# Deformable convolution and expert block on 8 cores: the sampling stage written out in another order

## The chip, the cores and the metric

The kernel runs on all 8 cores of one Trainium2 chip, four cores on each of its two dies. Every core takes one of the 8 images of the batch and runs the same program; the cores exchange nothing. The time of a run is that of the slowest core, in microseconds (us) on the device. A core has five engines that run beside one another and meet at semaphores: TensorE (PE, matrix products into the eight PSUM banks), VectorE (DVE), ScalarE (ACT), GpSimd (POOL, which works in SBUF only here) and SyncE (SP, which issues loads and stores).

## The reference

One image is 64 channels of 16 x 16 positions. It goes through a deformable 3 x 3 convolution with 8 groups of 8 channels, and then, token by token, through 16 small experts of which the two best count.

```python
x = x + conv(_ln_c(x))                       # layer norm over the channels
off  = conv2d(x, w_off,  b_off)              # per group, tap and position: a shift in y and one in x
attn = softmax(conv2d(x, w_attn, b_attn))    # per group and position, over the 9 taps
samp = bilinear_sample(x, base_y + off_y, base_x + off_x)
out  = einsum('bgnkhw,bgkhw,ognk->bohw', samp, attn, w_out) + b_out
...
t = t + experts(_ln_t(t))                    # top 2 of 16: (silu(x w1) * (x w2)) w3, weighted by the gate
```

## The kernel before

A core holds its 256 positions as two tiles of 128 tokens. Nine taps times two tiles make 18 **units**, and two units make a **group**, 0 to 8. Sampling is done by products: for each token a weight over a window of 4 rows x 16 columns (a row hat times a column hat) is laid out, transposed, and multiplied with the five row windows of the image; of the five results the right one is picked afterwards.

The front of the program loads the tokens, normalizes them (POOL gives the root), turns them over on PE, and runs two convolutions per tile: `conv_pos` (rows) and `conv_xl` (columns and attention logits). PE fills its idle time at the start with matmuls on a tile of zeros (`keep_warm`, L831). `copy_windows` (ACT, L769) brings the windows from a PSUM bank to SBUF, `copy_centres` (ACT, L775) the second tile's column positions `px`.

Then, for each group n:

- **Build n** (L275, function `build_weights`): 2 units x 8 group weights of 64, as one product of row factors and column hats. DVE does groups 0, 1, 3, 4, 6, with row factors in PSUM; POOL does 2, 5, 7, 8, with row factors in SBUF (`POOL_GROUPS`). There are four buffers `wgt`. The column hats come from `col_distances` (mostly POOL, L343) and two ACT steps (`abs_columns` L752, `hat_columns` L760); the row factors from `row_weights` on DVE (L467).
- **Transposes n** (PE, L897): four for each of the two units, into PSUM banks 2 and 3 in turn; **evacuations** (ACT, L725) bring each unit to one of three buffers `wgt_t`. An evacuation waits until the products of three units earlier are done.
- **Products n** (PE, L914): 16 for each unit, against the windows.
- **First window n** (ACT, L717) and **picks n** (DVE, L522): copy the first window's result, then four predicated copies, one after the other, that overwrite what lies in a later window. Products n+2 use the same banks and wait for picks n.

PE's order is: transposes 0, products 0, transposes 1 and 2, products 1, transposes 3, products 2, transposes 4 and so on. After products 5 and 6 the first tile's tail stands between them: `tail_transposes(0)` (L928), `tail_last(0)` (L938) and `tail_conv(0)` (L948, the output convolution); then `residual_norm` on DVE (L532 to L546), `y_transpose(0)` (L954) between products 7 and 8, the gate (L960), and the experts: `hidden` (L979 on PE, silu L816 on ACT, product L641 on DVE), `expert_out` (L993) and the weighted sum (L660). The second tile's tail runs among the first tile's experts.

All orders are written out by hand, engine by engine; an engine takes its instructions strictly in that order, and a wait holds up everything behind it. The bank of the window product is `WIN_BANK` 3, which is also the second transpose bank: so the transposes of unit 1 wait until `copy_windows` is done (`s_win`). `WROW_PIECES` says for which units one `row_weights` instruction makes the row factors.

Of the kernel before, what the change touches and what calls it, by code (L numbers as in the profile page):

```python
# [24 lines left out]
P = 128  # L25
# [23 lines left out]
WARM = (20, 5)  # L49
WGT_BUFS = 4  # L50

# [7 lines left out]
WROW_PIECES = ((0, 2), (2, 4), (4, 6), (6, 9), (9, 10), (10, 12), (12, 14), (14, 18))  # L59
POOL_GROUPS = (2, 5, 7, 8)  # L60
# [31 lines left out]
def block_kernel(nc, x_tokens, w_pos, w_xl, positions, small, w_out, gate, gate_bias, w1, w2, w3, out):  # L92
    with ExitStack() as ctx:
# [55 lines left out]
        wgt_t = [sb(f"wgt_t{i}", [P, PAIRS, P]) for i in range(3)]  # L149
# [33 lines left out]
        POS_BANKS, XL_BANKS, IMG_BANK, WIN_BANK = (0, 6), (1, 7), 2, 3  # L183
# [106 lines left out]
        def group_units(n):  # L290
            return (2 * n, 2 * n + 1)
# [18 lines left out]
        def _(pool):  # L310
# [64 lines left out]
            col_distances(1, 0)  # L375
            build(2)
            col_distances(1, 1)
# [11 lines left out]
        def _(dve):  # L389
# [82 lines left out]
            def soft(j, step):  # L472
# [19 lines left out]
                if step == "ashare":  # L492
                    dve.wait_ge(done, SOFT["arec"])
                    if j == 1:
                        dve.wait_ge(s_wrow, 4)
                    nc.vector.tensor_tensor(ashare, aexp[j], arec[:, j].unsqueeze(1).broadcast_to([P, KK, G]),
                                            ALU.mult).then_inc(done, 1)
# [97 lines left out]
            rows("b", "beyond")  # L595
# [3 lines left out]
            for step in ("count", "trow", "drow"):  # L599
                rows("b", step)  # L600
# [7 lines left out]
            build(1, group_units(1))  # L608
            for step in ("beyond", "count", "trow", "drow"):
                rows("c", step)  # L610
            row_weights(3)
# [3 lines left out]
            build(3, group_units(3))  # L615
            for step in ("asum", "arec", "ashare"):
                soft(1, step)
            for piece in range(4, len(WROW_PIECES)):
                row_weights(piece)
            pick(1)  # L620
            build(4, (8,))
            build(4, (9,))
            pick(2)
            pick(3)
            build(6, group_units(6))
# [58 lines left out]
        def _(act):  # L684
            act.dma_start(wp[:], w_pos).then_inc(s_wp, 16)
            act.dma_start(img_c[C:C + GRID, :], positions).then_inc(s_grid, 16)
            act.dma_start(cst[:], small).then_inc(s_cst, 16)

# [32 lines left out]
            def evacuate(u):  # L721
                act.wait_ge(s_tr, u + 1)
                if u >= 3:
                    act.wait_ge(s_mm, u - 2)
                nc.scalar.activation(wgt_t[u % 3][:], banks[:, TR_BANK + u % 2, :]  # L725
                                     .rearrange("p (a t) -> p a t", a=PAIRS), ACT.Copy).then_inc(s_ev, 1)
# [52 lines left out]
            hat_columns(0, 0)  # L779
            row_weights("b")  # L780
            abs_columns(0, 1)
            hat_columns(0, 1)
            evacuate(0)
            copy_windows()
            evacuate(1)
            copy_centres()
            abs_columns(0, 2)
            hat_columns(0, 2)
            first_window(0)
            evacuate(2)  # L790
            evacuate(3)
            row_weights("c")
            exponentials(1)
            for n in range(1, GROUPS):
                if n + 1 < GROUPS:
                    evacuate(2 * n + 2)
                    evacuate(2 * n + 3)
                first_window(n)
                if n < 4:
                    abs_columns(1, n - 1)  # L800
                    hat_columns(1, n - 1)
# [5 lines left out]
                if n == 6:  # L807
                    tail_last(0)
# [18 lines left out]
        def _(pe):  # L827
# [55 lines left out]
            conv_xl(1)  # L883

            def transposes(u):
# [5 lines left out]
                if u == 1:  # L891
                    pe.wait_ge(s_win, 2)
# [8 lines left out]
            def window_products(n):  # L901
                if n == 1:
                    pe.wait_ge(s_rows["c"], ROWS_OF["drow"])
                    pe.wait_ge(s_soft[1], SOFT["ash"])
                    pe.wait_ge(s_px, 2)
                if n >= 2:
                    pe.wait_ge(s_pick, (WINS - 1) * (n - 1))
                for u in group_units(n):
                    pe.wait_ge(s_ev, u + 1)
                    bank = MM_BANK + 2 * (n % 2) + u % 2  # L910
                    for a in range(PAIRS):
                        slots = banks[:, bank, 2 * SLOT * a:2 * SLOT * (a + 1)].rearrange("p (e x) -> p e x", e=2)
                        for half in HALVES:
                            last = nc.tensor.matmul(slots[half, :, 0:CW], wgt_t[u % 3][:, a, half], win[:, a],  # L914
# [84 lines left out]
            transposes(1)  # L999
            for n in range(GROUPS):  # L1000
# [86 lines left out]
```

## Time and profile before

| | |
|---|---|
| timed runs, slowest core, us | median 64.37 of 3 (64.34 to 64.52) |
| profiled execution, us | 64.19 |
| span of its slowest core, first to last instruction, us | 62.1 (core 3; all cores 61.5 to 62.1) |
| PE busy in the span | 50.1 us (81%) |
| VectorE busy | 45.7 us (74%) |
| ScalarE busy | 30.1 us (49%) |
| GpSimd busy | 17.6 us (28%) |

The profile covers one execution and shows the slowest core unless a core is named. The execution's own time is 2.09 us longer than the span: that part lies outside the first and the last instruction. Times in rows count from the span's start. In a row of the timeline the bracket says how long the engine was idle before it and what released it.

### The profile page before, as it was taken

What the parts mean: (1) busy time and instruction counts of PE and PEld (TensorE: products, weight loads), DVE (VectorE), ACT (ScalarE), POOL (GpSimd) and SP (SyncE); (2) the same over time, 40 slices, a digit from 0 to 9 for tenths busy, and PEclk for the clock granted to TensorE, in tenths of its full rate; (3) what the DMA queues carried; (4) which work ended last, traced back from release to release, by engine and by line L of the source; (5) the groups of instructions that cost most, each with busy time, mean ns of one, the idle gap of its engine ahead of it and who ended that gap; (6) DMA issues with size and microseconds to landing.
All of it is one profiled execution on the core that took longest, in us unless ns stands there. A gap on an engine that the chain in (4) does not pass through costs nothing.

```text
span 62.1 us, 2057 instructions; the slowest of 8 cores (61.5 to 62.1 us)
## 1 busy us (share of the span) xinstructions
PE 50.1 (81%) x803; PEld 42.6 (68%) x803; DVE 45.7 (74%) x173; ACT 30.1 (49%) x67; POOL 17.6 (28%) x30
## 2 busy tenths in 40 slices
PE   3996999526997999996999699999965997959400
PEld 2664899304985887885898588896944986849300
DVE  4544789989959799569534474789977499998870
ACT  0520306793929999799975536138031333032000
POOL 5119105600699109409950012030011003000000
PEclk9999999997569999999999999999999999999999
DMA  0792399893000000000000000000000000000000
GB/s 0 171 154 89 63 253 222 173 309 116 1 5 0 11 0 0 0 0 16 0 0 0 0 11 0 0 0 0 11 0 0 0 0 11 5 21 0 0 0 21
DMA packets 1553, 2.58 MB, mean 42 GB/s; under 512 B 772, under 2 KB 1160, under 8 KB 1416
## 3 DMA queue, kind: packets, MB, share of 16 engines
q1 hardware_dynamic: 1248, 2.25, 15.6%
q10 hardware_dynamic: 296, 0.21, 1.3%
q8 instruction: 6, 0.10, 0.6%
q14 instruction: 3, 0.02, 0.1%
HBM read 2.39 MB, written 0.07 MB: 40 GB/s over the span
## 4 chain that ended last, share of the span: by engine, by line
PE 43%; DVE 28%; issue 11%; ACT 11%; POOL 4%; POOLq 0%; DVEq 0%; ACTq 0%
PE banks L914 16%; PE banks L897 13%; DVE acc L660 6%; PE banks L979 5%; DVE hid L641 5%; ACT wgt_t L725 4%; ACT silu L816 3%; DVE wgt L275 2%; DVE samp L522 2%; PE banks L858 1%; PE banks L948 1%; POOL rstd L331 1%; PE banks L993 1%; DVE hrow L443 1%; DVE beyond L431 1%
## 5 line engine op out<-in xcount | busy, mean ns | idle before, releaser
L522 DVE COPY_PREDICATED samp<-beyond,banks 128x128 f32<-128x128 uint32 x36 | 10.9, 302 | 6.2 <-ACT samp L717 5.3
L897 PE MATMUL banks<-ident,wgt 128*128 128x128 f32 x72 | 10.6, 289 | 3.4 <-ACT win L769 1.7
L914 PE MATMUL banks<-win,wgt_t 128*64 128x80 f32 x288 | 13.0, 248 | 0.0
L725 ACT ACTIVATE wgt_t<-banks 128x512 f32<-128x512 f32 x18 | 10.6, 592 | 5.1 <-PE banks L897 3.1
L914 PEld LDWEIGHTS banks<-win,wgt_t 128*64 128x64 f32 x288 | 11.5, 147 | 1.6 <-issue 1.0
L897 PEld LDWEIGHTS banks<-ident,wgt 128*128 128x128 f32 x72 | 8.0, 145 | 5.1 <-DVE wgt L275 2.1
L816 ACT ACTIVATE silu<-banks 128x512 f32<-128x512 f32 x8 | 4.8, 598 | 10.2 <-PE banks L979 10.2
L275 POOL TENSOR_TENSOR wgt<-wrow,hcol 128x1024 f32<-128x1024 f32 x4 | 7.7, 1929 | 5.3 <-ACT hcol L760 5.3
L979 PE MATMUL banks<-y_ch,w12s 64*128 64x128 f32 x128 | 9.0, 283 | 0.1
L979 PEld LDWEIGHTS banks<-y_ch,w12s 64*128 64x128 f32 x128 | 7.7, 187 | 0.6 <-issue 0.2
L993 PE MATMUL banks<-w3s,hid 128*64 128x64 f32 x128 | 5.5, 228 | 1.9 <-DVE hid L641 1.9
L343 POOL TENSOR_TENSOR hcol<-px,cst 128x384 f32<-128x384 f32 (+1 forms) x5 | 4.3, 882 | 7.9 <-ACT px L775 4.3
L993 PEld LDWEIGHTS banks<-w3s,hid 128*64 128x64 f32 x128 | 4.4, 137 | 3.0 <-DVE hid L641 2.6
L641 DVE TENSOR_TENSOR hid<-silu,banks 128x512 f32<-128x512 f32 x8 | 5.5, 683 | 1.2 <-ACT silu L816 1.2
L275 DVE TENSOR_TENSOR wgt<-banks,hcol 128x512 f32<-128x512 f32 (+1 forms) x7 | 6.2, 915 | 0.1
L660 DVE SCALAR_TENSOR_TENSOR acc<-banks,disp,acc 128x64 f32<-128x64 f32 x28 | 6.1, 276 | 0.0
L831 PE MATMUL banks<-warm 128*128 128x256 bf16 x25 | 4.8, 368 | 1.1 <-DVE warm L390 1.1
L831 PEld LDWEIGHTS banks<-warm 128*128 128x128 bf16 x25 | 3.2, 133 | 2.2 <-DVE warm L390 1.1
L752 ACT ACTIVATE hcol<-hcol 128x384 f32<-128x384 f32 (+2 forms) x6 | 3.1, 517 | 2.9 <-DVE hcol L504 2.9
L364 POOL TENSOR_TENSOR rstd<-var_eps,minus_half 128x1 f32<-128x1 f32 x2 | 1.1, 550 | 10.3 <-DVE var_eps L542 10.3
L717 ACT ACTIVATE samp<-banks 128x128 f32<-128x128 f32 x9 | 2.5, 278 | 1.6 <-PE banks L914 1.6
L370 POOL TENSOR_TENSOR gexp<-euler,gdif 128x1 f32<-128x1 f32 x2 | 1.1, 547 | 7.6 <-DVE gdif L565 7.6
(100 smaller groups left out, 57.7 us busy)
## 6 DMA issues: line engine op xcount, KB each, us to landing
w12s<-in_w SPq DMA_DIRECT2D x2, 512.0 KB, 6.3
w3s<-in_w SPq DMA_DIRECT2D x1, 512.0 KB, 9.0
wxl<-in_w_xl SPq DMA_DIRECT2D x1, 360.0 KB, 4.6
wp<-in_w_pos ACTq DMA_DIRECT2D x1, 180.0 KB, 3.0
wo<-in_w_out SPq DMA_DIRECT2D x1, 160.0 KB, 6.9
x_tok<-in_x SPq DMA_DIRECT2D x1, 64.0 KB, 2.8
out_tokens<-result SPq DMA_DIRECT2D x2, 32.0 KB, 1.5
cst<-in_small ACTq DMA_DIRECT2D x1, 20.0 KB, 4.2
```

The source lines that it names most:

```text
L275: return eng.tensor_tensor(wgt[n % WGT_BUFS][:, lo:hi], row_factors(units[0], units[-1] + 1).unsqueeze(3).broadcast_to(shape), hcol[:, s, ...
L343: nc.gpsimd.tensor_tensor(hcol[:, SAMPLES * j + lo:SAMPLES * j + hi, :], px[:, j, lo:hi].unsqueeze(2).broadcast_to(shape), col_no.unsqueez ...
L522: nc.vector.copy_predicated(samp[:, 2 * n:2 * n + 2].rearrange("p u g c -> p (u g) c"), past[:, 2 * G * n:2 * G * (n + 1), v - 1].unsqueez ...
L641: nc.vector.tensor_tensor(hid[q % 2][:], silu[q % 2][:], banks[:, H2_BANK + q % 2, :], ALU.mult).then_inc(s_hid, 1)
L660: nc.vector.scalar_tensor_tensor(acc[:, j, e % 2], src, disp[:, j, e:e + 1], x1[:, j] if e == 0 else acc[:, j, e % 2], ALU.mult, ALU.add). ...
L725: nc.scalar.activation(wgt_t[u % 3][:], banks[:, TR_BANK + u % 2, :] .rearrange("p (a t) -> p a t", a=PAIRS), ACT.Copy).then_inc(s_ev, 1)
L816: nc.scalar.activation(silu[q % 2][:], banks[:, H1_BANK + q % 2, :], ACT.Silu).then_inc(s_silu, 1)
L831: nc.tensor.matmul(banks[:, MM_BANK, 0:2 * P], warm[:, 0:P], warm[:, 0:2 * P], start=True, stop=True)
L897: last = nc.tensor.transpose(banks[:, TR_BANK + u % 2, P * a:P * (a + 1)], wgt[n % WGT_BUFS][:, g:g + 2].rearrange("p g r w -> p (g r w)") ...
L914: last = nc.tensor.matmul(slots[half, :, 0:CW], wgt_t[u % 3][:, a, half], win[:, a], start=True, stop=True)
L979: last = nc.tensor.matmul(banks[:, bank + q % 2, P * i:P * (i + 1)], w12[rows, e, :], y_ch[rows, j], start=True, stop=True)
L993: last = nc.tensor.matmul(banks[half, EO_BANK + q % 2, C * i:C * (i + 1)], hid[q % 2][:, tokens], w3s[:, QUAD * (q % QUADS) + i, :], start ...
```

## The change

Some parts move between engines, others only in the order in which an engine takes them.

- ACT issues the load of the row weights `wp` last of its three loads, not first.
- `copy_windows` moves up on ACT, to just behind the first column hats, and `WIN_BANK` is 5 instead of 3. The wait for it moves from unit 1's transposes to products 0. `copy_centres` moves up, in front of the first evacuation. The second tile's first column hats are split around first window 0.
- POOL builds group 3 as well as 2 (DVE no longer does), and makes one more `col_distances` ahead of group 2. The row factors for unit 8 get a piece of their own, since units 6 and 7 now need theirs in SBUF.
- DVE: `beyond` of chunk b moves behind the first columns; builds 4 and 6 stand in front of picks 1 and 2.
- Evacuations have four buffers in place of three, and wait for the products of four units earlier.
- On ACT `tail_last(0)` stands between the two evacuations of group 7, not behind first window 6.
- PE gets four fill matmuls behind the last front convolution and four behind unit 1's transposes.

```diff
-WARM = (20, 5)
+WARM = (20, 5, 4, 4)
 WGT_BUFS = 4
+EVAC_BUFS = 4
...
-WROW_PIECES = ((0, 2), (2, 4), (4, 6), (6, 9), (9, 10), (10, 12), (12, 14), (14, 18))
-POOL_GROUPS = (2, 5, 7, 8)
+WROW_PIECES = ((0, 2), (2, 4), (4, 6), (6, 8), (8, 9), (9, 10), (10, 12), (12, 14), (14, 18))
+POOL_GROUPS = (2, 3, 5, 7, 8)
...
-        wgt_t = [sb(f"wgt_t{i}", [P, PAIRS, P]) for i in range(3)]
+        wgt_t = [sb(f"wgt_t{i}", [P, PAIRS, P]) for i in range(EVAC_BUFS)]
...
-        POS_BANKS, XL_BANKS, IMG_BANK, WIN_BANK = (0, 6), (1, 7), 2, 3
+        POS_BANKS, XL_BANKS, IMG_BANK, WIN_BANK = (0, 6), (1, 7), 2, 5
...
             col_distances(1, 0)
+            col_distances(1, 1)
             build(2)
-            col_distances(1, 1)
+            build(3)
             col_distances(1, 2)
             build(5)
...
-            rows("b", "beyond")
             first_columns()
             soft(0, "amax")
             soft(0, "ash")
-            for step in ("count", "trow", "drow"):
+            for step in ("beyond", "count", "trow", "drow"):
                 rows("b", step)
...
             build(1, group_units(1))
+            row_weights(3)
+            row_weights(4)
             for step in ("beyond", "count", "trow", "drow"):
                 rows("c", step)
-            row_weights(3)
             soft(1, "amax")
             soft(1, "ash")
             pick(0)
-            build(3, group_units(3))
             for step in ("asum", "arec", "ashare"):
                 soft(1, step)
-            for piece in range(4, len(WROW_PIECES)):
+            for piece in range(5, len(WROW_PIECES)):
                 row_weights(piece)
-            pick(1)
             build(4, (8,))
             build(4, (9,))
+            pick(1)
+            build(6, group_units(6))
             pick(2)
             pick(3)
-            build(6, group_units(6))
             pick(4)
...
-            act.dma_start(wp[:], w_pos).then_inc(s_wp, 16)
             act.dma_start(img_c[C:C + GRID, :], positions).then_inc(s_grid, 16)
             act.dma_start(cst[:], small).then_inc(s_cst, 16)
+            act.dma_start(wp[:], w_pos).then_inc(s_wp, 16)
...
-                if u >= 3:
-                    act.wait_ge(s_mm, u - 2)
-                nc.scalar.activation(wgt_t[u % 3][:], banks[:, TR_BANK + u % 2, :]
+                if u >= EVAC_BUFS:
+                    act.wait_ge(s_mm, u - EVAC_BUFS + 1)
+                nc.scalar.activation(wgt_t[u % EVAC_BUFS][:], banks[:, TR_BANK + u % 2, :]
...
             hat_columns(0, 0)
+            copy_windows()
             row_weights("b")
             abs_columns(0, 1)
             hat_columns(0, 1)
+            copy_centres()
             evacuate(0)
-            copy_windows()
             evacuate(1)
-            copy_centres()
             abs_columns(0, 2)
             hat_columns(0, 2)
+            abs_columns(1, 0)
             first_window(0)
             evacuate(2)
             evacuate(3)
+            hat_columns(1, 0)
...
                     evacuate(2 * n + 2)
+                    if n == 6:
+                        tail_last(0)
                     evacuate(2 * n + 3)
                 first_window(n)
-                if n < 4:
-                    abs_columns(1, n - 1)
-                    hat_columns(1, n - 1)
+                if n < 3:
+                    abs_columns(1, n)
+                    hat_columns(1, n)
...
-                if n == 6:
-                    tail_last(0)
...
             conv_xl(1)
+            keep_warm(WARM[2])
...
-                if u == 1:
-                    pe.wait_ge(s_win, 2)
...
             def window_products(n):
+                if n == 0:
+                    pe.wait_ge(s_win, 2)
...
             transposes(1)
+            keep_warm(WARM[3])
```

ACT before, from the first column hats to first window 0 (`win` is `copy_windows`, `wgt_t` an evacuation, `px` is `copy_centres`):

```order
L760 ACTIVATE hcol<-hcol 128x256
L707 ACTIVATE hrow<-hrow 128x224
L709 ACTIVATE hrow<-hrow 128x224
L752 ACTIVATE hcol<-hcol 128x512
L760 ACTIVATE hcol<-hcol 128x512
L725 ACTIVATE wgt_t0<-banks 128x512
L769 ACTIVATE win<-banks 64x4x40 x2
L725 ACTIVATE wgt_t1<-banks 128x512
L775 ACTIVATE px<-banks 128x72
L752 ACTIVATE hcol<-hcol 128x384
L760 ACTIVATE hcol<-hcol 128x384
L717 ACTIVATE samp<-banks 128x128
```

ACT of the changed program, from the same place:

```order
L761 ACTIVATE hcol<-hcol 128x256
L770 ACTIVATE win<-banks 64x4x40 x2
L708 ACTIVATE hrow<-hrow 128x224
L710 ACTIVATE hrow<-hrow 128x224
L753 ACTIVATE hcol<-hcol 128x512
L761 ACTIVATE hcol<-hcol 128x512
L776 ACTIVATE px<-banks 128x72
L726 ACTIVATE wgt_t0<-banks 128x512
L726 ACTIVATE wgt_t1<-banks 128x512
L753 ACTIVATE hcol<-hcol 128x384
L761 ACTIVATE hcol<-hcol 128x384
L753 ACTIVATE hcol<-hcol 128x384
```

The window copies moved up past five instructions, the copy of the centres past three, and both evacuations now stand together.

POOL before, from its first column distances (`wgt2` is group 2's buffer, `wgt1` group 5's, `wgt3` group 7's):

```order
L343 TENSOR_TENSOR hcol<-px,cst 128x512
L343 TENSOR_TENSOR hcol<-px,cst 128x384 x2
L275 TENSOR_TENSOR wgt2<-wrow,hcol 128x1024
L343 TENSOR_TENSOR hcol<-px,cst 128x384 x2
L275 TENSOR_TENSOR wgt1<-wrow,hcol 128x1024
L357 TENSOR_TENSOR samp<-samp,arec 128x128
L275 TENSOR_TENSOR wgt3<-wrow,hcol 128x1024
```

POOL of the changed program, from the same place (the first `wgt3` is now group 3's buffer):

```order
L344 TENSOR_TENSOR hcol<-px,cst 128x512
L344 TENSOR_TENSOR hcol<-px,cst 128x384 x3
L276 TENSOR_TENSOR wgt2<-wrow,hcol 128x1024
L276 TENSOR_TENSOR wgt3<-wrow,hcol 128x1024
L344 TENSOR_TENSOR hcol<-px,cst 128x384
L276 TENSOR_TENSOR wgt1<-wrow,hcol 128x1024
L358 TENSOR_TENSOR samp<-samp,arec 128x128
```

Of the three distances of 384 columns ahead of build 2, the last two are the second tile's; it was one before. Build 3 follows build 2 directly.

DVE before, from build 3 (behind picks 0) to build 6 (`wgt0` is group 4's buffer, the `x4` and `x8` are four predicated copies for each group):

```order
L275 TENSOR_TENSOR wgt3<-banks,hcol 128x1024
L487 TENSOR_REDUCE asum<-banks 128x8
L491 RECIPROCAL arec<-asum 128x8
L496 TENSOR_TENSOR banks<-banks,arec 128x72
L467 SCALAR_TENSOR_TENSOR banks<-hrow,banks 128x32
L467 SCALAR_TENSOR_TENSOR wrow<-hrow,banks 128x64
L467 SCALAR_TENSOR_TENSOR banks<-hrow,banks 128x64
L467 SCALAR_TENSOR_TENSOR wrow<-hrow,banks 128x128
L522 COPY_PREDICATED samp<-beyond,banks 128x128 x4
L275 TENSOR_TENSOR wgt0<-banks,hcol 128x512 x2
L522 COPY_PREDICATED samp<-beyond,banks 128x128 x8
L275 TENSOR_TENSOR wgt2<-banks,hcol 128x1024
```

DVE of the changed program, from picks 0:

```order
L524 COPY_PREDICATED samp<-beyond,banks 128x128 x4
L489 TENSOR_REDUCE asum<-banks 128x8
L493 RECIPROCAL arec<-asum 128x8
L498 TENSOR_TENSOR banks<-banks,arec 128x72
L469 SCALAR_TENSOR_TENSOR banks<-hrow,banks 128x32
L469 SCALAR_TENSOR_TENSOR wrow<-hrow,banks 128x64
L469 SCALAR_TENSOR_TENSOR banks<-hrow,banks 128x64
L469 SCALAR_TENSOR_TENSOR wrow<-hrow,banks 128x128
L276 TENSOR_TENSOR wgt0<-banks,hcol 128x512 x2
L524 COPY_PREDICATED samp<-beyond,banks 128x128 x4
L276 TENSOR_TENSOR wgt2<-banks,hcol 128x1024
L524 COPY_PREDICATED samp<-beyond,banks 128x128 x20
```

Build 3 is gone from DVE, build 4 stands ahead of picks 1, and build 6 between picks 1 and picks 2.

## Rows read from the trace of the kernel before

**Rows 1.** The page's chain that ended last, its shares by engine.
```profile
PE 43%; DVE 28%; issue 11%; ACT 11%; POOL 4%; POOLq 0%; DVEq 0%; ACTq 0%
```

**Rows 2.** Cores: span and mean granted clock of two of them.
```profile
core 1: 62.0 us, clock 0.997
...
core 3: 62.1 us, clock 0.973
```

**Rows 3.** PE, core 3: start, length, instructions, idle time before and its releaser.
```profile
5.96 0.71 PE L831 MATMUL banks<-warm 128*128 128x256 bf16 x5
...
14.51 0.76 PE L897 MATMUL banks<-ident,wgt 128*128 128x128 f32 x4 [1.72 <-ACT win L769]
15.21 2.40 PE L914 MATMUL banks<-win,wgt_t 128*64 128x80 f32 x32
...
19.31 1.12 PE L897 MATMUL banks<-ident,wgt 128*128 128x128 f32 x8 [0.34 <-ACT wgt_t L725]
...
21.62 1.09 PE L897 MATMUL banks<-ident,wgt 128*128 128x128 f32 x8
...
29.35 1.09 PE L897 MATMUL banks<-ident,wgt 128*128 128x128 f32 x8 [0.56 <-DVE wgt L275]
...
33.20 1.33 PE L914 MATMUL banks<-win,wgt_t 128*64 128x80 f32 x32
35.06 0.80 PE L948 MATMUL banks<-wo,samp_t 128*64 128x64 f32 x20 [0.53 <-ACT samp_t L735]
...
38.07 0.33 PE L954 MATMUL banks<-ident,y_tok 128*128 128x128 f32 x1
```

**Rows 4.** ACT, core 3: evacuation 0, the window copies, the copy of the centres.
```profile
13.27 0.60 ACT L725 ACTIVATE wgt_t<-banks 128x512 f32<-128x512 f32 x1
13.76 0.61 ACT L769 ACTIVATE win<-banks 64x160 f32<-64x160 f32 x2
...
15.81 0.23 ACT L775 ACTIVATE px<-banks 128x72 f32<-128x72 f32 x1
```

**Rows 5.** POOL, core 3: distances and build 2.
```profile
16.11 0.84 POOL L343 TENSOR_TENSOR hcol<-px,cst 128x384 f32<-128x384 f32 x1 [4.27 <-ACT px L775]
16.91 1.93 POOL L275 TENSOR_TENSOR wgt<-wrow,hcol 128x1024 f32<-128x1024 f32 x1
```

**Rows 6.** Stretches of cores 3 and 1: busy by engine, granted clock, DMA share, GB/s.
```profile
15.00:18.00 3.00, 3.00 (x36) 2.62 (x35) 2.23 (x9) 1.93 (x5) 1.89 (x2) 0.50 0.02 4
...
15.00:20.00 5.00, 3.88 (x51) 3.24 (x52) 4.76 (x13) 3.91 (x11) 3.57 (x4) 1.00 0.02 4
```

**Rows 7.** Core 1: evacuation 0 on ACT, products 6 on PE.
```profile
13.72 0.60 ACT L725 ACTIVATE wgt_t<-banks 128x512 f32<-128x512 f32 x1
...
33.07 1.33 PE L914 MATMUL banks<-win,wgt_t 128*64 128x80 f32 x32
```

**Rows 8.** DVE, core 3: picks 0, the row factors' start, picks 1, build 6.
```profile
17.97 1.31 DVE L522 COPY_PREDICATED samp<-beyond,banks 128x128 f32<-128x128 uint32 x4 [0.63 <-ACT samp L717]
...
20.62 0.23 DVE L487 TENSOR_REDUCE asum<-banks 128x8 f32<-128x72 f32 x1 [0.22 <-ACT banks L700]
...
22.05 1.31 DVE L522 COPY_PREDICATED samp<-beyond,banks 128x128 f32<-128x128 uint32 x4
...
28.07 1.23 DVE L275 TENSOR_TENSOR wgt<-banks,hcol 128x1024 f32<-128x1024 f32 x1
```

**Rows 9.** DMA issues of the page: kilobytes, us from issue to landing.
```profile
w3s<-in_w SPq DMA_DIRECT2D x1, 512.0 KB, 9.0
...
wp<-in_w_pos ACTq DMA_DIRECT2D x1, 180.0 KB, 3.0
...
x_tok<-in_x SPq DMA_DIRECT2D x1, 64.0 KB, 2.8
out_tokens<-result SPq DMA_DIRECT2D x2, 32.0 KB, 1.5
```

**Rows 10.** ACT's queue, core 3: start and length of the last of its three issues.
```profile
1.78 0.35 ACTq L687 DMA_DIRECT2D cst<-in_small  x1
```

More of the change, by code:

```diff
@@ L494, in soft @@
                     if j == 1:
-                        dve.wait_ge(s_wrow, 4)
+                        dve.wait_ge(s_wrow, 5)
                     nc.vector.tensor_tensor(ashare, aexp[j], arec[:, j].unsqueeze(1).broadcast_to([P, KK, G]),
@@ L913, in window_products @@
                         for half in HALVES:
-                            last = nc.tensor.matmul(slots[half, :, 0:CW], wgt_t[u % 3][:, a, half], win[:, a],
+                            last = nc.tensor.matmul(slots[half, :, 0:CW], wgt_t[u % EVAC_BUFS][:, a, half], win[:, a],
                                                     start=True, stop=True)
```

## The prediction

> **What bounds the kernel now.** I read the chain that ended last first: 43% of the span lies on PE, 28% on DVE, 11% on ACT and 4% on POOL [rows 1]; the reader is to see that no single engine sets the time and that the order of work has to be followed through. The sampling stage runs from about 12 to 40 us. Next, PE's timeline on core 3, the page's core [rows 3]. It shows two regimes. Before 19.31 PE mostly waits: unit 1's transposes stand 1.72 us for the window copies, and transposes 2 come last at 19.31. From there on PE is nearly closed: a group's transposes and products take 21.62 - 19.31 = 2.31 us, and the waits still visible are 0.34, 0.56 (for build 6) and 0.53 us (for the last evacuation of the tail). So the time is: when transposes 2 start, plus PE's own work, plus these holes. For the start I went back by releasers: transposes 2 need build 2, POOL's row at 16.91, which follows one distance of 0.84 us released by the copy of the centres [rows 5], and ACT takes that copy only at 15.81, behind both evacuations and the window copies [rows 4].
>
> The cores' view and the stretches add one thing [rows 2, 6]. Core 3 had the half clock (granted share 0.50, the 1.2 GHz level) from 15 to 18 us, after PE had mostly waited; there products 0 took 2.40 us, where products 6 take 1.33 [rows 3]. Core 1 stayed at 1.00 and is still only 0.1 us shorter, since its front is later: evacuation 0 at 13.72 against 13.27 [rows 4, 7]. Whatever gives the clock back helps core 3, not core 1, and the slowest core sets the time.
>
> **The change, part by part.** Times are core 3's unless said.
>
> *The copies on ACT, and POOL's order.* The copy of the centres now stands where evacuation 0 began, at 13.27. It ends at 13.50 instead of 15.81 + 0.23 = 16.04. POOL starts 0.07 us behind it, as it did (16.04 to 16.11). It makes two distances now, 0.80 us apart (16.91 - 16.11), so build 2 begins at 13.57 + 1.60 = 15.17, ends 1.93 later at 17.10 [rows 5], and transposes 2 start at 17.15 with the 0.05 us that a semaphore takes. That is 2.16 us before 19.31. Is PE free by then? The 1.72 us wait for the windows goes, evacuation 0 moves to 13.38 and evacuation 1 follows it, so products 0 run from about 14.0 to 15.4 at the full clock and transposes 1, about 1.05 us, end at 16.4: PE then waits some 0.7 us for POOL. What is late next is POOL, no longer the windows. The window copies cost 0.61 us [rows 4] and move ahead of the row hats of chunk b; I take nothing, because the first columns are also computed earlier on DVE and ACT waits for the row distances there anyway. The bounds are 0 and the whole 0.61.
>
> *PE from there.* Four pairs (transposes 2 and products 1, to transposes 5 and products 4) at 2.31 us are 9.24. From transposes 6 to products 6 lie 33.20 - 29.35 = 3.85 us, and products 6 take 1.33 [rows 3]. Together 14.42 us without a hole, so products 6 end at 17.15 + 14.42 = 31.57 instead of 33.20 + 1.33 = 34.53: 2.96 us earlier. On core 1 all is 0.45 later (17.60 + 14.42 = 32.02), against 33.07 + 1.33 = 34.40: 2.38 us earlier. The holes close because the fourth buffer lets an evacuation run one unit further ahead, because build 3 leaves DVE, and because build 6 stands two groups earlier.
>
> *Does DVE keep up?* Builds 4 and 6 now stand in front of picks 1 and 2, and products 3 and 4 wait for those picks. DVE was free at 17.97 - 0.63 = 17.34. One small row product more puts picks 0 at about 17.5, 1.31 us long. The sum of the exponentials to the row factors took 22.05 - 20.62 = 1.43, build 4 takes about as much as build 6, 1.23, and picks 1 take 1.31 [rows 8]: 17.5 + 1.31 + 1.43 + 1.23 + 1.31 = 22.8. Products 3 are due at 17.15 + 2 x 2.31 + 1.05 = 22.8. Picks 2 would end at 25.3 by whole durations, products 4 are due at 25.1. That is level, so I take a wait of 0, with 0.8 as the upper end: about the 0.56 of build 6 today [rows 3] and a little. Build 3 on POOL follows build 2 and ends near 19.0, before transposes 3 at 19.5; if POOL ran 0.5 us later, PE would see it.
>
> *The tail.* `tail_last(0)` moves up on ACT, and the 0.53 us ahead of the output convolution go [rows 3]. They bring nothing: from the end of products 6 at 34.53 to the y transpose at 38.07 are 3.54 us, and that chain runs over picks 6, the residual norm and POOL's root, all behind products 6. PE's own work in between is about 3.1 us, so the hole comes back in front of the y transpose. Behind it nothing changes.
>
> *The fills and the loads.* A fill matmul takes 0.71 / 5 = 0.14 us [rows 3], four take 0.57. Both sets stand where PE would wait (for build 0, and for evacuation 0): nothing, and up to 0.57 each if the cover were gone. `wp` is issued where `cst` was, at 1.78 [rows 10]; with its 3.0 us it lands near 4.8 [rows 9], and the first convolution starts at 5.96 + 0.71 = 6.67. In exchange the tokens have less beside them on the way: 64 KB took 2.8 us to land, 32 KB at the quiet end 1.5 [rows 9]. The Trainium skill ("DMA: Bandwidth & Descriptors", section "Queues, rings and completion order") says that each DMA engine takes turns, packet by packet, between the queues that have work for it; by that rule the tokens on SP's queue would gain from a `wp` that comes later on ACT's, as I assume below, and without the rule this term would be 0. I take 0.15 us, with 0 and 0.4 as bounds, for PE's 20 fills at the start, 0.14 us or more each, have to end first in any case.
>
> *Sum.* The slowest core is then core 1: 62.0 - 2.38 - 0.15 = 59.47 us. The profiled execution lies 64.19 - 62.1 = 2.09 above its span: 61.56. The median of the runs is 64.37 - 64.19 = 0.18 above that execution: 61.7.
>
> **The rivals.**
>
> *DVE becomes the bound.* Picks 1 and 2 end later than 22.8 and 25.1, for instance because ACT reaches the second exponential late. For it: the level sum above. Against it: my durations are whole, while instructions overlap a little. Price 0.2 to 0.8, time about 62.2.
>
> *The clock falls elsewhere.* Three us at 0.50 cost 1.5 us of PE's work, half of it covered while PE waits for POOL, none of it later: 62.5 to 63.2. For it: core 3 fell after such a stretch. Against it: with the fills PE has no long wait left between 6 and 31 us.
>
> *Picks and POOL's builds get in each other's way.* If picks 0 had to wait for build 3 they would end at 19.0 + 1.31 = 20.3 instead of 18.8, and the picks behind would hold products 3 for about 1.4 us: 63.1. Against it: picks 0 at 17.97 took 1.31 beside build 2 (16.91 to 18.84), and picks 1 took the same 1.31 later [rows 5, 8]. The Trainium skill has the mechanism: in "SBUF — State Buffer", section "Who interferes with whom", a DVE instruction with two SBUF inputs contends with a GpSimd instruction that reads SBUF, and the second one blocks. Whether a predicated copy with its mask in SBUF and its data in PSUM counts, the rows above answer with no.
>
> *The copies do not come earlier.* If ACT reached the centres only at 15.81, build 2 would end 0.80 later than now, at 19.64, and transposes 2 start at 19.7. On core 1 products 6 would then end at 19.7 + 0.45 + 14.42 = 34.57, against 34.40: the closed holes would pay for the distance, and the time would stay at about 64.4. Against it: only three ACT instructions of known length stand ahead of that copy behind the row hats.
>
> *Slower: `wp` lands late.* It now goes out last and beside the column weights. Every us beyond 6.67 costs a us, and from 6.67 + (64.37 - 61.7) = 9.3 on, 7.5 us after its issue, the kernel is slower than before. At the 9.0 us that `w3s` took [rows 9] it would land at 10.8 and the time would be 65.8. Against it: those 9.0 us were queued behind megabytes that are issued later here too.
>
> **How the numbers follow.** The forecast 61.7, with 61.2 to 62.0 of its own, gets 0.70; DVE as the bound 0.13; the clock 0.06; the ports 0.02; copies not earlier 0.04; `wp` 0.03; 0.02 stays for what I have not seen. The range runs from 60.9 (core 1's front 0.4 earlier and 0.4 of small overlaps) to 62.9, which takes in DVE and most of the clock's case. What a measurement can tell from no change is about 0.3%, 0.2 us: faster 0.92, the same 0.03 (part of the copies' case), slower 0.05 (`wp` and the unseen).
>
> **What would show it.** Right: the centres' copy near 13.3, build 2 ending near 17.1, transposes 2 near 17.2 on core 3's scale; no hole over 0.2 us from there to the output convolution; a wait of about 0.5 us in front of the first y transpose; a granted clock of 1.00 on all cores. Wrong: products 3 or 4 released by the picks (DVE bounds), a stretch at 0.50, build 3 over 2 us long, or a first convolution that waits for `wp`.

## The result and the profile after

The changed kernel took 61.42 us (median of 4 executions, 61.36 to 61.59), the kernel before 64.36 beside it; the ratio is 0.9552, with a 95% interval of 0.9514 to 0.959. The forecast was 61.7 us, with a range of 60.9 to 62.9. The profiled execution took 61.59 us, 2.09 more than its span of 59.5, as before.

The ratios of the changed versions leave out executions that lie far above the fastest of their kernel or have one die behind the other: two of six without the short fills (62.3 and 62.4 us, each with two cores at a mean clock of 0.96), two of six with 14 fills at the start, the profiled one among them, and one of seven with both copies late.

The page's chain that ended last, shares by engine; it answers to [rows 1].

```profile
PE 34%; DVE 31%; DMA 9%; POOL 7%; issue 6%; ACT 6%; ACTq 1%; POOLq 0%
```

PE's share fell from 43% to 34% and ACT's from 11% to 6%. New in it are 9% of DMA, which is the load of `wp`. The cores' view, two of eight, answers to [rows 2]. Where a core's mean clock is under 1.00, the fall lies in its last two or three us: up to 57 us the granted clock is 1.00 on all eight cores.

```profile
core 1: 59.1 us, clock 0.990
...
core 3: 59.5 us, clock 1.000
```

PE's timeline on core 3, the slowest and the page's core: start, length, instructions, idle time before and its releaser. It answers to [rows 3].

```profile
5.72 0.82 PE L834 MATMUL banks<-warm 128*128 128x256 bf16 x5
7.23 0.60 PE L861 MATMUL banks<-wp,img_a 128*64 128x72 f32 x12 [0.68 <-DMA wp<-in_w_pos]
...
14.76 1.33 PE L918 MATMUL banks<-win,wgt_t 128*64 128x80 f32 x32 [0.31 <-ACT wgt_t L726]
16.02 1.09 PE L899 MATMUL banks<-ident,wgt 128*128 128x128 f32 x8
17.78 1.09 PE L899 MATMUL banks<-ident,wgt 128*128 128x128 f32 x8 [0.67 <-POOL wgt L276]
...
20.06 1.09 PE L899 MATMUL banks<-ident,wgt 128*128 128x128 f32 x8
...
23.36 1.33 PE L918 MATMUL banks<-win,wgt_t 128*64 128x80 f32 x32
...
26.90 1.09 PE L899 MATMUL banks<-ident,wgt 128*128 128x128 f32 x8
...
30.75 1.33 PE L918 MATMUL banks<-win,wgt_t 128*64 128x80 f32 x32
31.91 0.75 PE L952 MATMUL banks<-wo,samp_t 128*64 128x64 f32 x20
...
35.61 0.33 PE L958 MATMUL banks<-ident,y_tok 128*128 128x128 f32 x1 [0.67 <-DVE y_tok L548]
```

Three things are to be seen. Products 0 take 1.33 us, no longer 2.40. Transposes 2 start at 17.78 and not 19.31, and what they wait for is build 2 on POOL. From there to the output convolution no row has a bracket: a pair of transposes and products takes 20.06 - 17.78 = 2.28 us, and products 6 end at 30.75 + 1.33 = 32.08, where they ended at 34.53. Two rows speak against the forecast's working: the first convolution waits 0.68 us for `wp`, and it starts at 7.23 and not at 6.67.

ACT, core 3: the copy of the centres and evacuations 0 and 1 [rows 4]; then POOL: two distances, and builds 2 and 3 in one row [rows 5].

```profile
13.90 0.23 ACT L776 ACTIVATE px<-banks 128x72 f32<-128x72 f32 x1
14.03 1.08 ACT L726 ACTIVATE wgt_t<-banks 128x512 f32<-128x512 f32 x2
```

```profile
14.21 1.64 POOL L344 TENSOR_TENSOR hcol<-px,cst 128x384 f32<-128x384 f32 x2 [2.17 <-ACT px L776]
15.80 3.82 POOL L276 TENSOR_TENSOR wgt<-wrow,hcol 128x1024 f32<-128x1024 f32 x2
```

DVE, core 3: picks 0, picks 1, build 6, and picks 2 and 3 in one row [rows 8].

```profile
17.88 1.31 DVE L524 COPY_PREDICATED samp<-beyond,banks 128x128 f32<-128x128 uint32 x4
...
21.79 1.31 DVE L524 COPY_PREDICATED samp<-beyond,banks 128x128 f32<-128x128 uint32 x4
23.00 1.23 DVE L276 TENSOR_TENSOR wgt<-banks,hcol 128x1024 f32<-128x1024 f32 x1
24.15 2.53 DVE L524 COPY_PREDICATED samp<-beyond,banks 128x128 f32<-128x128 uint32 x8
```

Picks 1 end at 23.10, and products 3, which wait for them, start at 23.36: DVE is 0.26 us ahead of PE, no more. Stretches of core 3: length, busy time of PE, PE's weight loads, DVE, ACT and POOL, granted clock, DMA share, GB/s [rows 6].

```profile
15.00:18.00 3.00, 2.33 (x42) 2.00 (x38) 2.86 (x10) 2.91 (x8) 3.00 (x4) 1.00 0.35 118
...
20.00:28.00 8.00, 8.00 (x134) 7.00 (x132) 6.95 (x21) 6.84 (x16) 6.53 (x5) 1.00 0.02 4
```

The clock stays at 1.00 where it was 0.50, and PE is busy in all of the 8 us from 20 to 28. Last, the page's DMA issues: kilobytes, and us from issue to landing [rows 9].

```profile
wxl<-in_w_xl SPq DMA_DIRECT2D x1, 360.0 KB, 5.5
wp<-in_w_pos ACTq DMA_DIRECT2D x1, 180.0 KB, 5.5
...
x_tok<-in_x SPq DMA_DIRECT2D x1, 64.0 KB, 1.9
...
cst<-in_small ACTq DMA_DIRECT2D x1, 20.0 KB, 5.6
```

The two queues on core 3, start and length of an issue [rows 10]:

```profile
1.18 0.42 SPq L297 DMA_DIRECT2D wxl<-in_w_xl  x1
...
1.69 0.44 ACTq L688 DMA_DIRECT2D wp<-in_w_pos  x1
```

The tokens land 0.9 us sooner, but `wp` takes 5.5 us and not 3.0. It lands at 1.69 + 5.5 = 7.2, half a us behind `wxl` (1.18 + 5.5 = 6.7); `cst`, 20 KB and issued just before `wp` on the same queue, takes 5.6 us as well, where it took 4.2.

### The profile page after: what moved, and what is told of

It reads as the page before. It is cut to its first block, busy times and chain, and to the rows that moved or that the text cites. A ratio compares the mean times of both kernels' runs of the same rounds, so it can differ in the third digit from the quotient of the medians.

```text
span 59.5 us, 2074 instructions; the slowest of 8 cores (59.0 to 59.5 us)
## 1 busy us (share of the span) xinstructions
PE 49.4 (83%) x811; PEld 42.2 (71%) x811; DVE 44.4 (75%) x173; ACT 29.8 (50%) x67; POOL 19.5 (33%) x31
## 4 chain that ended last, share of the span: by engine, by line
PE 34%; DVE 31%; DMA 9%; POOL 7%; issue 6%; ACT 6%; ACTq 1%; POOLq 0%
PE banks L918 15%; PE banks L899 10%; DMA wp<-in_w_pos 9%; DVE acc L661 7%; DVE hid L642 5%; DVE samp L524 4%; PE banks L983 4%; POOL wgt L276 3%; ACT silu L819 2%; POOL rstd L365 2%; POOL hcol L344 2%; PE banks L861 1%; DVE y_tok L548 1%; PE banks L997 1%; PE banks L958 1%
## 5 line engine op out<-in xcount | busy, mean ns | idle before, releaser
L918 PE MATMUL banks<-win,wgt_t 128*64 128x80 f32 x288 | 12.0, 236 | 0.3 <-ACT wgt_t L726 0.3
L918 PEld LDWEIGHTS banks<-win,wgt_t 128*64 128x64 f32 x288 | 10.5, 137 | 1.8 <-issue 1.2
L899 PE MATMUL banks<-ident,wgt 128*128 128x128 f32 x72 | 9.9, 280 | 1.0 <-POOL wgt L276 0.7
L726 ACT ACTIVATE wgt_t<-banks 128x512 f32<-128x512 f32 x18 | 9.8, 590 | 1.2 <-PE banks L899 1.2
L276 POOL TENSOR_TENSOR wgt<-wrow,hcol 128x1024 f32<-128x1024 f32 x5 | 9.6, 1932 | 1.2 <-ACT hcol L761 1.1
L834 PE MATMUL banks<-warm 128*128 128x256 bf16 x33 | 6.5, 366 | 1.1 <-DVE warm L392 1.1
L834 PEld LDWEIGHTS banks<-warm 128*128 128x128 bf16 x33 | 4.2, 131 | 2.6 <-DVE warm L392 1.1
L276 DVE TENSOR_TENSOR wgt<-banks,hcol 128x512 f32<-128x512 f32 (+1 forms) x6 | 5.0, 864 | 0.1
```

What stands on the lines that cost most here:

```text
L276: return eng.tensor_tensor(wgt[n % WGT_BUFS][:, lo:hi], row_factors(units[0], units[-1] + 1).unsqueeze(3).broadcast_to(shape), hcol[:, s, ...
L726: nc.scalar.activation(wgt_t[u % EVAC_BUFS][:], banks[:, TR_BANK + u % 2, :] .rearrange("p (a t) -> p a t", a=PAIRS), ACT.Copy).then_inc(s ...
L834: nc.tensor.matmul(banks[:, MM_BANK, 0:2 * P], warm[:, 0:P], warm[:, 0:2 * P], start=True, stop=True)
L899: last = nc.tensor.transpose(banks[:, TR_BANK + u % 2, P * a:P * (a + 1)], wgt[n % WGT_BUFS][:, g:g + 2].rearrange("p g r w -> p (g r w)") ...
L918: last = nc.tensor.matmul(slots[half, :, 0:CW], wgt_t[u % EVAC_BUFS][:, a, half], win[:, a], start=True, stop=True)
```

## The experiments

Each kernel is the changed one with one edit, unless said; the name in brackets is that of the run. Ratios are to the kernel before, run beside each. The changed kernel's is 0.9552, and 1% of it is 0.64 us.

**Both copies late** (copies_late). On ACT the window copies stand behind evacuation 0 again and the centres' copy behind evacuation 1.

```diff
-copy_windows()
 row_weights("b") ...
-copy_centres()
 evacuate(0)
+copy_windows()
 evacuate(1)
+copy_centres()
```

> The changed kernel with one part undone: on ACT the window copies stand behind evacuation 0 and the copy of the centres behind evacuation 1 again. Theory A (the gain is the earlier start of transposes 2, set by the copy of the centres and POOL's build 2 behind it): the centres' copy moves by two evacuations and the window copies, some 1.0 to 1.6 us, PE's 0.7 us wait for build 2 grows by as much, all behind it shifts: 62.4 to 63.0 against 61.4. Rival B (the gain is PE without holes, the start matters little since PE waits for other things there): at most 0.3 us, 61.4 to 61.7.

Measured: 64.45 us, ratio 1.0044 (1.0024 to 1.0065). The price is larger than either theory gave: the whole gain is gone, with all other edits in place. PE's timeline on core 0, the slowest here, from transposes 2 on, and three of its stretches:

```profile
19.05 1.09 PE L899 MATMUL banks<-ident,wgt 128*128 128x128 f32 x8 [1.92 <-POOL wgt L276]
20.07 2.09 PE L918 MATMUL banks<-win,wgt_t 128*64 128x80 f32 x32
22.10 1.93 PE L899 MATMUL banks<-ident,wgt 128*128 128x128 f32 x8
```

```profile
18.00:20.00 2.00, 0.95 (x8) 0.86 (x8) 1.32 (x6) 1.58 (x6) 2.00 (x2) 1.00 0.00 0
20.00:21.00 1.00, 1.00 (x20) 0.93 (x20) 0.90 (x6) 0.83 (x2) 1.00 (x2) 0.72 0.05 16
21.00:22.00 1.00, 1.00 (x18) 0.92 (x14) 1.00 (x2) 0.00 (x0) 1.00 (x2) 0.50 0.00 0
```

PE waits 1.92 us for build 2, and behind the wait its granted clock falls to 0.50, the 1.2 GHz level: products 1 take 2.09 instead of 1.33, transposes 3 take 1.93 instead of 1.09. Seven of the eight cores show such a fall; core 3 waits the same 1.92 us, keeps 1.00 up to 58 us and has a span of 60.6 us, core 0 one of 62.3. That suggested two prices in one edit, which the next run separates. What the edit does not separate are the two copies. Products 0 wait 0.60 us for the window copies here, but that is covered, since PE is free again at 17.13 and then waits for build 2. On ACT, however, the centres' copy stands 1.62 us behind the start of evacuation 0 (15.18 and 13.56), and some 0.6 of that are the window copies ahead of it.

**Both copies late, and PE kept busy** (late_filled). As above, with 12 fill matmuls more on PE. The code counts units of half a group: its `transposes(2)` begins transposes 1, so the fills stand one step further ahead than the text on record says, behind products 0; the wait in front of transposes 2 shrinks all the same.

```diff
+keep_busy(12)
 transposes(2)
```

> The changed kernel with both copies late, as in copies_late (64.45 us), and 12 fill matmuls on PE in front of transposes 2, where PE waited 1.92 us for build 2 there. Theory A: copies_late lost about 1.1 us because transposes 2 start later, and the rest, about 1.9 us, because the granted clock fell to 0.50 behind that wait. Then the fills keep the clock at 1.00 on all cores, transposes 2 start where they did (18.2 to 19.1), products 1 take 1.33 again and not 2.1, and the time is 62.2 to 63.2 us. Theory B: the loss comes from the order alone (ACT and POOL late, their consumers behind them), the fall of the clock is covered by other waits: 64.0 us or more, with a clock of 1.00.

Measured: 62.85 us, ratio 0.9814 (0.9789 to 0.984). Theory A holds. PE on core 0 again:

```profile
15.60 1.48 PE L838 MATMUL banks<-warm 128*128 128x256 bf16 x12
...
18.62 1.09 PE L903 MATMUL banks<-ident,wgt 128*128 128x128 f32 x8 [0.66 <-POOL wgt L276]
19.64 1.33 PE L922 MATMUL banks<-win,wgt_t 128*64 128x80 f32 x32
```

The 1.92 us of waiting have become 12 fills and a wait of 0.66; transposes 2 start late as before, but products 1 take 1.33, and every core's mean clock is 0.984 or more. So of what the copies' place is worth, 1.0044 - 0.9814 = 2.3%, 1.5 us, is the clock, and 0.9814 - 0.9552 = 2.6%, 1.7 us, is the later start, each within some 0.3 us. Core 0's own rows agree on the start: from its first convolution to transposes 2 are 19.05 - 6.89 = 12.16 us in copies_late, 18.62 - 6.41 = 12.21 here, and 17.35 - 6.80 = 10.55 in the changed kernel. Useless work of 1.48 us, done while PE would have waited, bought 1.5 us.

**Three evacuation buffers** (bufs3).

```diff
-EVAC_BUFS = 4
+EVAC_BUFS = 3
```

> The changed kernel with three evacuation buffers instead of four. Theory A, as the prediction has it (the fourth buffer is among what closes PE's holes): an evacuation waits for the products of three units earlier again, holes of 0.1 to 0.3 us come back in some groups: 61.6 to 62.2. Rival B (with the builds early enough PE does not need the fourth buffer: unit u's buffer is free when products of unit u-3 end, one unit of 0.63 us before its transposes are evacuated): no change, 61.4 within 0.2.

Measured: 61.24 us, ratio 0.9533 (0.9513 to 0.9553). The fourth buffer brings nothing; PE has no hole without it either.

**Builds 4 and 6 behind the picks again** (picks_first).

```diff
+pick(1)
 build(4, ...)
-pick(1)
-build(6, group_units(6))
 ...
+build(6, group_units(6))
```

> The changed kernel with DVE's builds 4 and 6 behind picks 1 and picks 3 again. Theory A (the order on DVE closes holes: build 4 is due for transposes 4, and a pick in front of it costs up to 1.3 us of DVE): transposes 4 or 6 wait for the build, 0.5 to 1.0 us in all: 61.9 to 62.4. Rival B (DVE has slack now that build 3 has left it): within 0.2 of 61.4.

Measured: 62.26 us, ratio 0.9705 (0.9679 to 0.9731). PE on core 3, transposes 6:

```profile
27.35 1.09 PE L899 MATMUL banks<-ident,wgt 128*128 128x128 f32 x8 [0.57 <-DVE wgt L276]
```

The wait of before for build 6, 0.56 us [rows 3], is back. With smaller delays ahead of it the way from transposes 2 (17.22) to the end of products 6 (32.53) becomes 15.31 us, 1.01 more than the 14.30 of the changed kernel, and the ratio gives 1.5%, 1.0 us. This order is worth 1 us.

**Group 3 built on DVE again** (dve3).

```diff
-POOL_GROUPS = (2, 3, 5, 7, 8)
+POOL_GROUPS = (2, 5, 7, 8)
...
 build(2)
-build(3)
...
 pick(0)
+build(3, group_units(3))
```

> The changed kernel with group 3 built on DVE again, behind picks 0; the rest as changed. Theory A (build 3 on DVE delays builds 4, 6 and picks 1, 2 by 1.2 us, and DVE had no slack): PE waits 0.4 to 0.9 us in the groups 3 to 5: 61.8 to 62.3. Rival B (POOL has to do one build less, so builds 5, 7, 8 come earlier and this pays for it): within 0.2 of 61.4.

Measured: 62.13 us, ratio 0.9677 (0.966 to 0.9694). PE on core 3, transposes 3 and products 3:

```profile
19.99 1.09 PE L899 MATMUL banks<-ident,wgt 128*128 128x128 f32 x8 [0.23 <-DVE wgt L276]
...
23.82 1.33 PE L918 MATMUL banks<-win,wgt_t 128*64 128x80 f32 x32 [0.45 <-DVE samp L523]
```

The build holds PE by 0.23 us and pushes picks 1, which hold products 3 by 0.45. DVE's 0.26 us of slack in the changed kernel exist because this build left it; the move is worth 1.25%, 0.8 us.

**`wp` issued first of ACT's three loads, as before** (wp_first).

```diff
+act.dma_start(wp[:], w_pos)
 act.dma_start(img_c[...], positions)
 act.dma_start(cst[:], small)
-act.dma_start(wp[:], w_pos)
```

> The changed kernel with the row weights' load issued first of ACT's three again; the rest as changed. In the changed kernel the tokens landed 1.9 us after issue instead of 2.8, the row weights 5.5 instead of 3.0, and PE stood 0.68 us for the row weights ahead of the first convolution. Theory A (the new order of the loads gives with one hand and takes with the other: the front starts no earlier): within 0.3 of 61.4. Rival B (the late landing costs its 0.68 us on the slowest core): 60.7 to 61.0. Rival C (the earlier tokens are worth what the prediction gave them or more): 61.6 to 61.9.

Measured: 61.48 us, ratio 0.9551 (0.9512 to 0.959). The page's DMA issues:

```profile
wxl<-in_w_xl SPq DMA_DIRECT2D x1, 360.0 KB, 4.4
wp<-in_w_pos ACTq DMA_DIRECT2D x1, 180.0 KB, 2.9
...
x_tok<-in_x SPq DMA_DIRECT2D x1, 64.0 KB, 2.7
```

The tokens land 0.8 us later and `wp` 2.6 us sooner, both counted from their issues, and there is no difference in the end.

**Without the two sets of four fills** (no_fill).

```diff
-WARM = (20, 5, 4, 4)
+WARM = (20, 5, 0, 0)
```

> The changed kernel without the two sets of four fill matmuls. Theory A (the fills stand where PE waits and cost nothing; without them a core may fall to the half clock near 14 us as in the kernel before, and half of that is covered by PE's wait for build 2): 61.4 to 62.2, with a stretch at 0.50 on some cores. Rival B (the transposes and products now stand close enough to hold the clock by themselves): within 0.2 of 61.4, granted clock 1.00 in every stretch from 12 to 20 us.

Measured: 61.28 us, ratio 0.952 (0.9476 to 0.9564). The fills neither cost nor bring anything here: in the profiled execution PE then waits 0.90 and 0.76 us where they stood, and 0.67 for build 2 as before, with a granted clock of 1.00 from 10 to 20 us on every core. PE on core 3:

```profile
12.02 1.25 PE L899 MATMUL banks<-ident,wgt 128*128 128x128 f32 x8 [0.90 <-DVE wgt L276]
14.03 1.33 PE L918 MATMUL banks<-win,wgt_t 128*64 128x80 f32 x32 [0.76 <-ACT wgt_t L726]
15.29 1.09 PE L899 MATMUL banks<-ident,wgt 128*128 128x128 f32 x8
17.05 1.09 PE L899 MATMUL banks<-ident,wgt 128*128 128x128 f32 x8 [0.67 <-POOL wgt L276]
```

Whether they prevent what two of its six executions show, cores at a mean clock of 0.96, these few cannot settle; but in the 50 executions of this document that have 20 fills at the start and both sets, copies_late aside, no core is under 0.98.

**Build 2 ahead of the second distance on POOL** (pool_swap).

```diff
-col_distances(1, 1)
 build(2)
+col_distances(1, 1)
 build(3)
```

> The changed kernel with one more change: on POOL build 2 stands ahead of the second distance of the second tile instead of behind it. Theory A (POOL's chain sets the start of transposes 2, PE waits 0.67 us for it): build 2 ends 0.80 us earlier, PE follows by up to 0.67, less what DVE's picks then hold back: 60.7 to 61.2. Rival B (DVE's level chain of picks takes over at once): within 0.2 of 61.4.

Measured: 61.21 us, ratio 0.9501 (0.9462 to 0.954). PE on core 1, transposes 2:

```profile
17.17 1.12 PE L899 MATMUL banks<-ident,wgt 128*128 128x128 f32 x8 [0.34 <-ACT wgt_t L726]
```

The wait falls from 0.67 to 0.34, and ACT's evacuation ends it now, no longer POOL. A part is lost again behind it: from transposes 2 to the end of products 6 core 1 takes 14.49 us, in the changed kernel 14.30. The interval overlaps that of the changed kernel, so a gain is not shown.

**The last copy of the tail behind first window 6 again** (tail_late).

```diff
-if n == 6:
-    tail_last(0)
 evacuate(2 * n + 3)
 first_window(n)
+if n == 6:
+    tail_last(0)
```

> The changed kernel with the last copy of the first tile's tail behind first window 6 again. Theory A, as the prediction has it (a wait in front of the output convolution is paid back in front of the y transpose, because the residual norm waits for picks 6 anyway): a hole of about 0.5 us ahead of the output convolution, none ahead of the y transpose, time within 0.2 of 61.4. Rival B (the hole is on the path): 61.8 to 62.0.

Measured: 61.46 us, ratio 0.9555 (0.9518 to 0.9592). PE on core 1, the output convolution and the y transpose:

```profile
32.38 0.80 PE L952 MATMUL banks<-wo,samp_t 128*64 128x64 f32 x20 [0.53 <-ACT samp_t L736]
...
35.40 0.33 PE L958 MATMUL banks<-ident,y_tok 128*128 128x128 f32 x1
```

The hole of 0.53 us is back in its old place, and the 0.67 us in front of the y transpose are gone: the same wait, moved.

**`wp` on SP's queue, between the tokens and `wxl`** (wp_sp).

```diff
 sp.dma_start(x_tok[:], x_tokens)
+sp.dma_start(wp[:], w_pos)
 sp.dma_start(wxl[:], w_xl)
 ...
-act.dma_start(wp[:], w_pos)
```

> The changed kernel with the load of wp on SP's queue, between the tokens and wxl, and not on ACT's. Theory A: the position weights' landing holds the kernel on the cores that waited for it (0.68 to 1.10 us on four of eight, while the other four start at 6.8); in line behind the tokens wp lands near 4 us on all, the tokens still at about 1.9, the first convolution starts at 6.2 to 6.9 everywhere, and the time is 61.0 to 61.3. Theory B: PE's fills at the start end at 5.3 to 5.7 and set the front on the slowest core in any case, and wxl behind wp takes back the rest: 61.3 to 61.6, no change.

Measured: 61.09 us, ratio 0.9518 (0.9483 to 0.9553). `wp` lands 3.9 us after its issue and the tokens 1.9, as theory A said, and on no core does the first convolution wait for it: it starts between 5.79 and 6.93 us. But the late end of that, 6.84 on core 3 and 6.93 on core 5, the two slowest cores, is set by PE's fills, as theory B said. By ratio the gain is 0.2 us, and the interval overlaps: not shown.

**Two of these together** (swap_wp). Build 2 first on POOL, and `wp` on SP's queue.

> Both single gains that the traces point to in one kernel: POOL's build 2 ahead of the second distance (1,1) (pool_swap, 61.21) and wp on SP's queue behind the tokens (wp_sp). Theory A: the front and POOL's chain add up, the first convolution starts at 6.2 to 6.9 and transposes 2 wait 0.35 us or less: 60.7 to 61.1. Theory B: behind an earlier build 2 the picks on DVE bind, and an earlier front is what all engines share, so only the front's part counts: no less than pool_swap or wp_sp alone, 61.1 to 61.3.

Measured: 61.11 us, ratio 0.9532 (0.9506 to 0.9557). Not less than either alone. No version beats the changed kernel by more than the comparison resolves.

**That, with 14 fills at the start and not 20** (swap_wp14).

```diff
-WARM = (20, 5, 4, 4)
+WARM = (14, 5, 4, 4)
```

> swap_wp with 14 and not 20 fill matmuls at the start of PE's program, which end at 5.3 us in the changed kernel, while the tokens land at 1.9. Theory A: those fills hold the transposes of the tokens; with 14 these start 0.4 to 0.8 us earlier, so does everything behind them, and the time is 60.3 to 60.8. Theory B: the normalised tokens are ready only near 5 us, and PE's clock is not up by then with fewer fills, so the transposes and the convolutions run at half clock: no gain, 60.9 to 61.6.

Measured: 62.41 us, ratio 0.9701 (0.9654 to 0.9748), by the ratios 1.7% or 1.1 us above swap_wp: theory B, and worse than it said. PE on core 0, and then on core 2, of the same execution:

```profile
5.25 0.66 PE L841 MATMUL banks<-ident,xn 128*128 128x128 f32 x2 [1.02 <-DVE xn L409]
5.70 1.27 PE L834 MATMUL banks<-warm 128*128 128x256 bf16 x5
6.90 0.99 PE L861 MATMUL banks<-wp,img_a 128*64 128x72 f32 x12
...
5.24 0.49 PE L841 MATMUL banks<-ident,xn 128*128 128x128 f32 x2 [1.02 <-DVE xn L409]
5.57 0.71 PE L834 MATMUL banks<-warm 128*128 128x256 bf16 x5
6.29 0.60 PE L861 MATMUL banks<-wp,img_a 128*64 128x72 f32 x12
```

Both cores wait 1.02 us for the normalised tokens, but on core 0 the five fills behind take 1.27 us and the convolution step 0.99, on core 2 0.71 and 0.60. Cores 0, 1, 3, 5 and 6 go on slowly and have spans of 60.1 to 60.6 us; cores 2, 4 and 7 have 58.3 to 58.4. The other five executions show the same two groups of cores, 57.9 to 58.6 and 59.5 to 60.6 us. With 20 fills the five behind them take 0.71 to 1.27 us too (cores 6 and 4 of the changed kernel), but there the convolution step takes 0.60 on all eight cores. So cutting the 20 fills to 14 does not pay, though on the eight cores of the changed kernel PE does not wait for the tokens behind them.

## Why the prediction was right, and where not

*The copies and POOL's chain: right, step by step.* On core 3 everything lies 0.63 us later than forecast; 0.56 of that have one cause, below, and 0.07 are not traced. Against the copy of the centres (13.90), the first distance follows 0.31 us later (forecast 0.30), build 2 ends at 15.80 + 1.91 = 17.71, 3.81 later (forecast 3.83), and PE waits 0.67 us for it (forecast 0.7). copies_late shows that without this place the gain is gone. The window copies show no cost beyond those 0.07 us; I had taken nothing. The clock gave core 1 nothing, as I had it: that core had 1.00 up to 61 us in the kernel before and still went from 62.0 to 59.1 us. What I had not seen is that in the new order a late copy costs the clock on nearly every core (copies_late, late_filled), so that about half of its price there is a consequence of the wait and not the wait.

*PE without a hole: right in size, one of its three reasons wrong.* From transposes 2 to the end of products 6 are 32.08 - 17.78 = 14.30 us, forecast 14.42. Of the reasons named, build 6 further ahead (1.0 us, undone together with build 4) and build 3 off DVE (0.8 us) are shown; "the fourth buffer lets an evacuation run one unit further ahead" is wrong: without it nothing is lost.

*DVE level, a wait of 0: right.* The 22.8 at which picks 1 were to end, against transposes 2 at 17.15, is 5.65 us behind them; measured 23.10 - 17.78 = 5.32. The whole durations of the sum overstate by 0.3 us what overlaps a little, about the 0.26 us of slack. dve3 shows the rival's price: 0.8 us, the upper end of what I gave it.

*The ports: the rival stayed out.* Picks 0 took 1.31 us beside build 3, and builds 2 and 3 took 1.91 each. The Trainium skill ("SBUF — State Buffer", section "Who interferes with whom") has a DVE instruction with two SBUF inputs contend with GpSimd's reads; with a mask in SBUF and data in PSUM no such block is seen here.

*The tail: right.* From the end of products 6 to the y transpose lie 35.61 - 32.08 = 3.53 us, before 3.54, and tail_late moves the hole to and fro at no cost. The wait in front of the y transpose is 0.67 us, where I had put about 0.5.

*The loads: the step that failed.* "`wp` is issued where `cst` was, at 1.78; with its 3.0 us it lands near 4.8". It took 5.5 us and landed at about 7.2, 0.5 us after the 6.67 of the first convolution on core 3, whose front slipped from 6.67 to 7.23; that was one of my own signs of being wrong. Cores 0, 6 and 7 waited for it too, 0.70 to 1.10 us. I carried a duration over from a row in which `wp` was issued ahead of `wxl`. That the order makes it is shown: 5.5 us in its new place, 2.9 in the old one (wp_first), 3.9 ahead of `wxl` on SP's queue (wp_sp). Why it makes so much is not: `wxl` was under way beside it, but `cst` ahead of it took 5.6 us too, and in wp_sp `wp`, `wxl` and `cst` had all landed by 6.7 us on every core. The Trainium skill ("DMA: Bandwidth & Descriptors", section "Queues, rings and completion order") says that a DMA engine takes turns, packet by packet, between the queues that have work for it; wp_first agrees in that the tokens on SP's queue take 0.8 us longer when `wp` stands ahead on ACT's. The 0.15 us that I gave the front for the earlier tokens are not seen on the time: with the old order of the loads the ratio is 0.9551, with the new one 0.9552, each to about 0.004. Where `wp` does not hold the first convolution, PE's fills do (wp_sp shows that with `wp` early).

*The sum.* I named core 1 as the slowest, with a span of 59.47; it had 59.1, 0.37 less, of which 0.21 are its front (the first convolution at 6.82 and not 7.18, 0.36 us earlier where I took 0.15), and core 3, on which `wp` came late, set it with 59.5. That the span came out so near is thus partly luck: on core 3 my steps gave 62.1 - 2.96 - 0.15 = 58.99, and the missed 0.56 us of its front make 59.55. The execution was to take 61.56 and took 61.59; the median lies 0.17 under it and not 0.18 over it, which is all of the 0.3 us between forecast and result.

## What to carry to other kernels

A wait of the matmul engine has two prices, its own length and the clock behind it; with fills that do nothing in the wait the second can be measured apart, here 1.5 of 3.2 us. When a load changes its place in the queues, do not carry its duration along: here the same 180 KB took 2.9 to 5.5 us, by their place. After a change of many edits, take them back singly: here three carry the gain (the copies, the order of the builds, one build moved), which undone singly cost 3.2, 1.0 and 0.8 us. That is more than the 2.9 of the whole, so such prices can't be added up. Four others (the fourth buffer, the order of the loads, the short fills, the last copy of the tail) are worth nothing that can be measured; `beyond` behind the first columns and the split column hats were not undone singly.

## What the runs showed of the chip beyond that

A wait of 1.92 us on PE was followed by a granted clock of 0.50 on seven cores of eight and by 1.00 on the eighth; waits of 0.90, 0.76 and 0.67 us one after another, on core 3 without the short fills, left it at 1.00.

At the start PE can run at nearly half pace while the granted clock reads 1.00. With 14 fills at the start, core 0 took 1.27 us for five fills where core 2 took 0.71. Its stretch from 6 to 8 us has the granted clock third from the end:

```profile
6.00:8.00 2.00, 2.00 (x23) 1.47 (x23) 0.95 (x3) 0.58 (x2) 0.01 (x1) 1.00 0.01 3
```

So at the start the pace is read from the length of equal instructions and not from that column. The Trainium skill ("TensorE: Matmul & The Clock Gate", section "Part 1: The HAM clock gate") says that the array begins at half its clock and is let up after sustained work; the lengths agree with that, though why core 0 stayed slow and core 2 did not, after the same wait of 1.02 us, is open. The length of that wait does not decide it: cores 3 and 6 waited 0.51 us and went on slowly, core 4 waited 0.89 and did not.
